# Empty expert tiles moved to the front, with six filler products instead of nine behind the totals

**Profiler page.** The page is one execution under the profiler, slowest core; times in us unless marked ns, Lnnn a source line. Parts: engine busy times, 40 slices in busy tenths (PEclk is TensorE's granted clock), DMA queues, the critical chain, the costliest instruction groups (busy, mean ns, idle before and its releaser), DMA issues.

```text
span 1283.1 us, 21779 instructions
## 1 busy us (share of the span) xinstructions
PE 1245.9 (97%) x7348; PEld 1082.3 (84%) x7348; DVE 517.5 (40%) x1116; ACT 444.4 (35%) x914; POOL 272.3 (21%) x217
## 2 busy tenths in 40 slices
PE   6999999999999999999999999999999999998993
PEld 5898888889898888888898988888888989875782
DVE  5233333343434333343434343333434343375555
ACT  4433333333333333333333333333333333342331
POOL 4221211212122211122121222111211212214221
PEclk9999999999999999999999999999999999998997
DMA  8322222112222222221122222222112222188847
GB/s 281 95 87 78 87 87 70 57 62 86 86 86 86 78 78 86 86 65 58 65 86 86 86 86 71 84 86 86 62 54 72 86 86 87 47 303 304 308 138 246
DMA packets 53410, 135.67 MB, mean 106 GB/s; under 512 B 5696, under 2 KB 9920, under 8 KB 49024
## 3 DMA queue, kind: packets, MB, share of 16 engines
q1 hardware_dynamic: 50256, 124.97, 29.7%
q0 software_dynamic: 3120, 10.26, 2.2%
HBM read 87.32 MB, written 47.89 MB: 105 GB/s over the span
## 4 chain that ended last, share of the span: by engine, by line
PE 94%; DVE 3%; DMA 1%; issue 1%; ACT 1%; SPq 0%; DVEq 0%; POOLq 0%
PE ps_proj L1189 15%; PE ps_proj L1191 15%; PE ps_proj L1190 15%; PE ps_vo L1191 10%; PE ps_vo L1189 10%; PE ps_vo L1190 9%; PE ps_o L1256 4%; PE ps_s L1215 4%; PE ps_o L1261 4%; PE ps_kv L1251 4%; PE ps_t L1213 2%; PE ps_t L1473 1%; PE ps_o L1483 1%; DVE stats L805 1%; DMA given<-lanes 0%
## 5 line engine op out<-in xcount | busy, mean ns | idle before, releaser
L1189 PE MATMUL ps_proj<-xl,wh 128*128 128x512 f32 x768 | 323.5, 421 | 1.9 <-DVE xl L822 1.9
L1191 PE MATMUL ps_proj<-xh,wl 128*128 128x512 f32 x768 | 302.0, 393 | 0.0
L1190 PE MATMUL ps_proj<-xh,wh 128*128 128x512 f32 x768 | 299.6, 390 | 0.0
L584 ACT ACTIVATE kn<-ps_t,cst 128x128 f32<-128x128 f32 x210 | 77.1, 367 | 431.5 <-PE ps_t L1213 431.5
L863 DVE TENSOR_TENSOR pm<-ps_s,cst 128x128 f32<-128x128 f32 x240 | 70.0, 291 | 338.3 <-PE ps_s L1215 338.3
L470 POOL TENSOR_TENSOR qdT<-qT,cst 128x512 f32<-128x512 f32 x62 | 94.6, 1526 | 384.2 <-ACT qT L616 202.9
L1191 PEld LDWEIGHTS ps_proj<-xh,wl 128*128 128x128 f32 x768 | 144.1, 188 | 33.7
L1189 PEld LDWEIGHTS ps_proj<-xl,wh 128*128 128x128 f32 x768 | 145.2, 189 | 23.9 <-DVE xl L822 2.8
L1190 PEld LDWEIGHTS ps_proj<-xh,wh 128*128 128x128 f32 x768 | 145.4, 189 | 22.6
L1189 PE MATMUL ps_vo<-wl,xh 128*128 128x256 f32 x512 | 154.4, 302 | 0.0
L881 DVE SCALAR_TENSOR_TENSOR kv<-kv,cst,ps_kv 128x128 f32<-128x128 f32 x180 | 62.6, 348 | 214.0 <-PE ps_kv L1251 214.0
(11 more groups left out here) (210 smaller groups left out, 1916.0 us busy)
## 6 DMA issues: line engine op xcount, KB each, us to landing
raw<-weights SPq DMA_DIRECT2D x33, 1280.0 KB, 6.9
slots_at<-blank SPq DMA_DIRECT2D x71, 258.0 KB, 7.3
piece<-experts SPq DMA_DIRECT2D x32, 256.0 KB, 2.8
pieces_hi<-piece_hi SPq DMA_DIRECT2D x32, 256.0 KB, 2.0
pieces_lo<-piece_lo SPq DMA_DIRECT2D x32, 256.0 KB, 2.0
we<-pieces_hi SPq DMA_DIRECT2D x8, 1024.0 KB, 10.5
we<-pieces_lo SPq DMA_DIRECT2D x8, 1024.0 KB, 13.6
rows<-slots_at SPq DMA_DIRECT2D x23, 258.0 KB, 4.0
```

Of the source, the lines that this page charges most:

```text
L584: nc.scalar.activation(kn_sb[:, :], ps_t[:, 0:HD], ACT.Copy, scale=cst[prev][:, KD:KD + 1]).then_inc(kn_ready, 1)
L1189: nc.tensor.matmul(ps, stat[0], mov[1], start=first, stop=False)
L1190: nc.tensor.matmul(ps, stat[0], mov[0], start=False, stop=False)
L1191: return nc.tensor.matmul(ps, stat[1], mov[0], start=False, stop=last)
```

**Old kernel.**

| what | us |
|---|---|
| median of 3 runs (lowest, highest) | 1290.71 (1288.28, 1291.58) |
| the profiled execution: its time, its span | 1284.96, 1283.1 |
| TensorE busy | 1245.9 (97%) |
| VectorE, ScalarE, GpSimd busy | 517.5, 444.4, 272.3 |
| totals done, fillers begin | 1174.65 |
| first expert product | 1189.37 |
| expert products, 1195 to 1263: TensorE busy of 68 us | 67.72 |
| second lane's reloads issued | 1268.01 |

**Reference program.**

```python
def _layernorm(x, axis=-1, eps=1e-05): ...
# 1,024 tokens, width 512; 32 heads of 128
x = x + _L0_attn_ref(_layernorm(x), qkv_w, out_w, gate_w, norm_w)   # gated linear attention with decay
x = x + _L0_ffn_ref(_layernorm(x), W_gate, b_gate, W_e, b_e)

def _L0_ffn_ref(x, W_gate, b_gate, W_e, b_e):
    TOP_K = 2                                    # of 8 experts
    logits = x @ W_gate + b_gate
    _, top_idx = jax.lax.top_k(logits, TOP_K)
    y_all = jax.nn.relu(jnp.einsum('bsd,edh->bseh', x, W_e) + b_e)
    y = jnp.take_along_axis(y_all, top_idx[..., None], axis=2)
    return y.mean(axis=2)
```

**Change tried.** The slot tiles are renumbered: unused ones come first. The first three row buffers move to space that does not overlap the scatter's source (`cst`, `kn`, `kv`, `blank`). A load of one of the first three waits for the whole scatter only if its tile is used; other loads wait for it as before. The plan gains `shifted`, `unused`, `needs_rows` and `place_of`. The filler products read `be` instead of `blank`, and six instead of nine stand behind the totals.

```diff
+EMPTY = 3
...
-        rows = [over(f"rows{j}", [P, ROW], at_rows + 4 * (HID + 8) * j) for j in range(AHEAD)]
+        rows = [over(f"rows{j}", [P, ROW], place) for j, place in enumerate(
+            [at_cst, at_cst + 4 * (HID + 8), at_blank] + [at_rows + 4 * (HID + 8) * k for k in range(AHEAD - EMPTY)])]
...
-            sp.wait_ge(plan_ready, 2)
+            sp.wait_ge(plan_ready, 3)
             places = [nc.sync.value_load(slot_tile[0:1, n:n + 1], min_val=0, max_val=DUMMY + DUMMIES - 1)
                       for n in range(AHEAD)]
             for e in range(LATE):
                 sp.wait_ge(we_in[e], 32)
                 sp.sem_inc(at_hand, 1)
-            sp.wait_ge(scattered, 16 * TILES * TOP_K)
             for n in range(AHEAD):
+                if n < EMPTY:
+                    there = nc.sync.value_load(needs_rows[0:1, n:n + 1], min_val=1, max_val=2)
+                    sp.wait_ge(rows_there, there)
+                elif n == EMPTY:
+                    sp.wait_ge(rows_there, 2)
                 sp.dma_start(rows[n][:, :], slots_at[places[n]]).then_inc(rows_in[n], 16)
...
             pool.wait_ge(blanked, 16 * (DUMMY + DUMMIES))
+            pool.sem_inc(rows_there, 1)
             for t in range(TILES):
...
+            pool.wait_ge(scattered, 16 * TILES * TOP_K)
+            pool.sem_inc(rows_there, 1)
...
+                link(nc.vector.tensor_scalar(shifted[:, :], ends[:, :], ends[:, EXPERTS - 1:], float(SLOT_TILES),
+                                             ALU.subtract, ALU.add))
...
-                link(nc.vector.tensor_tensor(past[:, :, :], ends[:, :].unsqueeze(1).broadcast_to(wide),
+                nc.vector.tensor_scalar(unused[:, :], numbers, ends[:, EXPERTS - 1:], float(SLOT_TILES),
+                                        ALU.add, ALU.is_lt).then_inc(unused_ready, 1)
+                link(nc.vector.tensor_tensor(past[:, :, :], shifted[:, :].unsqueeze(1).broadcast_to(wide),
                                              numbers.unsqueeze(2).broadcast_to(wide), ALU.is_le))
                 link(nc.vector.tensor_reduce(which[:, :], past[:, :, :], AX_X, ALU.add))
-                nc.vector.tensor_scalar(slot_expert[:, :], which[:, :], float(EXPERTS - 1), None,
-                                        ALU.min).then_inc(plan_ready, 1)
+                nc.vector.tensor_copy(slot_expert[:, :], which[:, :]).then_inc(plan_ready, 1)
...
-                link(nc.vector.scalar_tensor_tensor(which[:, :], which[:, :], float(AREA // P), numbers, ALU.mult, ALU.add))
+                dve.wait_ge(unused_ready, 1)
+                nc.vector.tensor_scalar(needs_rows[:, :], unused[:, 0:EMPTY], -1.0, 2.0, ALU.mult, ALU.add).then_inc(plan_ready, 1)
+                link(nc.vector.tensor_scalar(place_of[:, :], numbers, ends[:, EXPERTS - 1:], -float(SLOT_TILES),
+                                             ALU.add, ALU.add))
+                link(nc.vector.scalar_tensor_tensor(place_of[:, :], unused[:, :], float(DUMMY + DUMMIES), place_of[:, :],
+                                                    ALU.mult, ALU.add))
+                link(nc.vector.scalar_tensor_tensor(which[:, :], which[:, :], float(AREA // P), place_of[:, :],
+                                                    ALU.mult, ALU.add))
                 nc.vector.tensor_tensor(slot_tile[:, :], which[:, :], start[:, :], ALU.subtract).then_inc(plan_ready, 1)
...
-                                             ends[:, EXPERTS - 2:EXPERTS - 1].broadcast_to([P, LEADS]), ALU.is_lt))
+                                             shifted[:, EXPERTS - 2:EXPERTS - 1].broadcast_to([P, LEADS]), ALU.is_lt))
...
             def keep_warm(n):

                 pe.wait_ge(x2_ready, 7)
+                pe.wait_ge(be_in, 16)
                 for _ in range(n):
-                    nc.tensor.matmul(ps_t[:, :], ident[:, :], blank[:, 0:HID], start=True, stop=True)
+                    nc.tensor.matmul(ps_t[:, :], ident[:, :], be[:, 0, :], start=True, stop=True)
...
-            keep_warm(9)
-
-            pe.wait_ge(plan_ready, 2)
+            keep_warm(6)
+
+            pe.wait_ge(plan_ready, 3)
             turn_rows(0)
```

More of the change, by code:

```diff
@@ L130, in layer @@
         yacc = sb("yacc", [P, TILES, ROW])
+        at_cst = here()
         cst = [sb(f"cst{j}", [P, CCOLS]) for j in range(2)]
@@ L151, in layer @@
         negm = sb("negm", [P, TILES])
+        at_blank = here()
         blank = sb("blank", [P, ROW])
@@ L179, in layer @@
         first_lane = sb("first_lane", [P, TURNS], I32)
+        shifted = sb("shifted", [P, EXPERTS])
+        unused = sb("unused", [P, SLOT_TILES])
+        place_of = sb("place_of", [P, SLOT_TILES])
+        needs_rows = sb("needs_rows", [P, EMPTY], I32)
         edge = sb("edge", [P, SLOT_TILES])
@@ L280, in layer @@
         goes_ready = sem("goes_ready")
+        unused_ready = sem("unused_ready")
+        rows_there = sem("rows_there")
         first_in = sem("first_in")
@@ L1165, in _ @@
             plan()
-            dve.wait_ge(plan_ready, 2)
+            dve.wait_ge(plan_ready, 3)
             dve.wait_ge(be_in, 16)
```

**After the run.** Change in run time: +0.34%.

The changed kernel takes 1291.81 us (median of 22 runs, 1290.63 to 1296.74) where the kernel before, timed beside it, takes 1288.64 us (22 runs, 1285.1 to 1291.73). The ratio is 1.0034, with a 95% interval of 1.0025 to 1.0042: slower by 4.4 us (3.2 to 5.4).

What follows compares the result with a forecast made beforehand. TensorE was taken to wait for the first slot tile behind VectorE's plan, SyncE's register reads and the row load. 0.9 + 2.8 + 1 = 4.7 us, of which 4.3 taken, gave 1295.0 us, range 1289.0 to 1299.0.

Steps and rivals of the forecast that it cites:

- my cases: Outcomes for the whole kernel: faster by over 0.3% (chance 0.09), within 0.3% (0.41), slower by over 0.3% (0.50).
- The step for the end: At the end, the first reload starts two or three tiles later; its additions reach into the second: 0 to 2 us.
- The step for the start: Before the first tile, five more VectorE operations (1.0 us) and one register read (0.65 us): first load 0.9 us later.
- The clock step: In the first expert tile and a half, after about 5 us idle, half speed for about 5.6 us: 2.8 us lost.

**Why the prediction was right, and where its terms were mis-sized.**

The prediction was 1295.0 us, slower by 4.3 us, from a sum of 0.9 us at the start, 2.8 us of lost clock and 1 us at the end (4.7 us, of which I took 4.3). The kernel came out 4.4 us slower (1.0034, interval 1.0025 to 1.0042; 1291.81 us against 1288.64 timed beside it). The direction and the difference held; the shares did not. The forecast had started from 1290.71 us, a median of three runs, so the time itself came out 3.2 us under it. The terms measured 1.4, 1.7 and 2.9 us in the traces, 6.0 in all, so that the sum came near the timed 4.4 us is partly luck: the clock term was too large and the end term too small. The 0.34% also lies close to the 0.3% that parted my cases, and the interval reaches to both sides of it.

**The main cause is at the end: the first lane is read back three tiles later.** With the empty tiles at the front, only the two tiles of expert 7 still come after the tiles that the first reload waits for, where five came before. The reload (the reading back of the first lane, 2 MB, which waits until all tiles of experts 0 to 6 have landed) goes out 0.4 us ahead of the last bias addition instead of 10.2 us, and lands 9.5 us behind it; VectorE waits 8.8 us, and sixteen additions of 0.6 us stand in one row behind the landing. The kernel before with this delay alone took 1.0033 times its time (1.0022 to 1.0045), within the intervals as much as the whole change. The changed kernel with the reload back at its old point, reading as many bytes from the input, took 1.0010 (0.9998 to 1.0023).

**The step for the end, "say 1 us", was mis-sized: it measured 2.9 us in the trace of the change and 3.1 us in that of the delay alone.** I had said that the first reload would start two or three tiles later and that its 4.9 us of additions would reach into the second reload (that of the second lane, when all tiles have landed), and left out two things. First, the slower half of the reload lands 9.4 us after its issue (9.3 us before the change), and as it waits for results to land, the last tile's products are all but done when it goes out (0.4 us before the last bias addition): next to nothing covers it. The chain that ended last runs through this landing. Second, its transfer runs beside the last tile's results: these landed 6.1 us after their issue (1272.68 to 1278.8) instead of 2.9, so the second reload went out 8.3 us after the last bias addition instead of 5.1. Here nothing waited for that, as the second lane's additions followed the first's at once; by these figures it would alone have put the additions off by some 3.2 us, an estimate that no run tests. The Trainium skill, "DMA: Bandwidth & Descriptors", section "Queues, rings and completion order", says that a DMA engine takes packets from its queues in turn. The trace agrees so far as it goes: the results, issued 2.1 us behind the second half of the reload, landed 1.2 us ahead of it, neither undisturbed nor behind all of it.

**The step for the start held in its mechanism.** I read from SyncE's wait of only 0.7 us for the scatter of the rows that the scatter was not what held the first row load, and put it down to SyncE's register reads. The chain of the changed kernel shows them one by one: 0.65 us each, 4.57 us for seven. The five VectorE operations lengthened the plan by 1.0 us, and the first load went out 0.95 us later, counted from the totals (0.9 predicted). The first product of an expert came 1.4 us later, as the reads between the loads also drew the first two tiles apart. With each tile's own reads put directly before its load, the first load went out 4.1 us sooner; but the second, which TensorE needs too before that product, came 1.9 us behind it and took 3.9 us to land, so the first product gained 2.5 us and the time nothing (1.0035 of the kernel before, 1.0016 to 1.0054).

**The clock step was right in kind and too large.** I had said that with three filler products fewer TensorE would idle about 5 us, and that the clock would fall to half for 5.6 us, 2.8 us lost. TensorE idled 6.6 us before the first rows, its granted clock stood at 0.50, and the first tile took 4.9 us from its first product to its bias addition instead of 3.2: 1.7 us, not 2.8. The turns of the rows already fell into the time at half clock, and only some 3.5 us of products were left in it. Twelve fillers instead of six filled the gap and brought the 3.2 us back in the trace, and six instead of nine in the kernel before cost its first tile the clock as well. The Trainium skill, "TensorE: Matmul & The Clock Gate", Part 1, says "the default state is throttled, and activity releases the throttle"; the three traces agree: after 6.6 and 5.2 us of idle time the first tile began at half clock, and with the gap filled it ran at full.

**What stays open** is how much the start weighs in the median. The traces count 3.1 us up to the first bias addition and 2.9 at the end, 6.0 in all, against 4.4 us timed (3.2 to 5.4); the changed kernel without the late reload lost 1.3 us, anywhere from -0.3 to 3.0. Neither twelve fillers nor the reordered reads moved the time visibly, though their traces gain 1.7 and 1.8 us up to the first bias addition; six fillers in the kernel before, which lose 2.0 us there in the trace, measured 1.0004 (0.9991 to 1.0017). Runs of one kernel spread over 6 us, so differences of 1 to 2 us at the start are not settled here.

**What to carry to other kernels.**

When work is reordered so that something is no longer last, look for what had been hidden behind it: here three empty tiles at the end gave a 2 MB reload the time to land, and the start gained nothing to set against that. Before taking away a wait, read how long the engine waits in it; a wait of 0.7 us is worth at most 0.7 us, and what stands in front of it is the next limit. Register reads on the engine that issues a load are work with a price of their own; a load that stands behind its own read alone goes out sooner, though here the time did not follow.

**What the runs showed of the hardware.**

A read of one value into a SyncE register took 0.65 us (seven in 4.57 us), against 0.36 us for issuing a load. A scatter of 128 rows that landed in 2.9 us with no reload in flight took 6.1 us beside a 2 MB reload. With SyncE's reads reordered, three loads of 258 KB issued 1.9 and 1.6 us apart landed after 3.1, 3.9 and 4.3 us, the last of them issued when the scatter's packets had ended; in the kernel before, the first load landed after 2.8 us. In three kernels TensorE idled 5.2 to 6.6 us before the first rows and began the first tile at half clock (granted clock 0.50). With SyncE's reads reordered the granted clock was 0.50 from 1188 to 1194 us as well, though TensorE waited no more than 2.1 us at a time before that; there the clock's fall is not explained by one long idle time.
